# Periods of the rescaling in the second cross attention, and the order of the first one's prologue

### What does this kernel compute?

```python
# first: 16 heads of 16, with a mask
scores = jnp.einsum('bhqd,bhkd->bhqk', q, k) / np.sqrt(D_K)
scores = jnp.where(mask == 0, -1e12, scores)
weights = jax.nn.softmax(scores, axis=-1)
out = jnp.einsum('bhqk,bhkd->bhqd', weights, v)
...
# second: 16 heads of 64; keys and values are both context @ Wm, beside those of x itself
mem = _split_heads(memories @ Wm)
k = jnp.concatenate([k, mem], axis=2)
v = jnp.concatenate([v, mem], axis=2)
attn = jax.nn.softmax(jnp.einsum('bhid,bhjd->bhij', q, k) * scale, axis=-1)
out = jnp.einsum('bhij,bhjd->bhid', attn, v)
```

### Which lines change?

Three edits. In `L1` the factors are made and transposed one period later (ScalarE's exponential in period 3 of eight instead of 2, transpose and multiplication in 4 instead of 3), and the sums are added in period 5 instead of 6; `L0` keeps its periods. In the prologue of `L0` the context of block 0 stands ahead of the query's projection, and the first seven projected tiles stand ahead of the query's transposes. Three clearings move from VectorE to GpSimd, and the load of the second block's mask waits until the first is converted.

```diff
-        self.added_at = 6 if kept else 5
+        self.added_at = 5
+        self.factors_at = 4 if kept else 3
...
-        factors = [("factors", h // 8 - 1)] if h % 8 == 3 and not (kind == "first" and h == 3) else []
+        factors = [("factors", h // 8 - 1)] if h % 8 == self.factors_at and not (kind == "first" and h < 8) else []
...
-                    if kind != "first":
+                    if kind == "first":
+                        sp.wait_ge(mask_ready, 1)
+                    else:
                         sp.wait_ge(L0.negmax, b * HEADS)
-                        sp.sem_inc(sp_asked, 1)
+                    sp.sem_inc(sp_asked, 1)
                     mask_load(b + 1, (m + 1) % 3)
...
+            pool.memset(bk16[:, :], 0.0)
+            pool.memset(qx[:, 0:2048], 0.0)
+            pool.memset(O[:, :], 0.0).then_inc(stage("x0.cleared"), 1)
             after(pool, "headmask")
             mask_convert(0, 0)
...
-                if h % 8 == 2 and not (kind == "first" and h == 2):
+                if h % 8 == L.factors_at - 1 and not (kind == "first" and h < 8):
...
             layernorm("x0", X[:, :], xn[:, :])
-            take("x0.xT", xT[:, :, :], ps_ring[:, 0:D].rearrange("p (c n) -> p c n", c=DC))
+            take("x0.xT", xT[:, :, :], ps_s[:, 1024:1024 + D].rearrange("p (c n) -> p c n", c=DC))
+            context(L0, [(g, L0.at_first(g), i + 1) for i, g in enumerate(L0.context_groups())])
             arrived(dve, "x0")
-            after(dve, "x0.q")
-            split_weights([(w[:, :, q * P:(q + 1) * P], q * D + v * P, P)
-                           for q in range(2) for v, w in enumerate((wk0, wv0))]).then_inc(stage("x0.w16"), 1)
-
-            after(dve, "ident")
-            link(dve.memset(bk16[:, :], 0.0))
+            after(dve, "x0.cleared")
             link(dve.tensor_scalar(bk16[0:2, :], bkf[:, 0:D], WSCALE, None, ALU.mult))
...
+            split_weights([(w[:, :, q * P:(q + 1) * P], q * D + v * P, P)
+                           for q in range(2) for v, w in enumerate((wk0, wv0))]).then_inc(stage("x0.w16"), 1)
+            after(dve, "x0.q")
             link(dve.tensor_tensor(qn[:, 0:D], ps_o[:, 0:D], rows[:, BQ0, :], ALU.add))
...
-            link(dve.memset(qx[:, 0:2048], 0.0))
...
-            link(ins)
-            dve.memset(O[:, :], 0.0).then_inc(stage("x0.qx"), 1)
+            ins.then_inc(stage("x0.qx"), 1)
+            first_values(L0, range(TILES))
             after(dve, "x0.qxT")
...
             after(pe, "ident")
-            turn_norm("x0.xT", "x0.xn", xn)
+            after(pe, "x0.xn")
+            turn(xn, ps_s[:, 1024:1024 + D], DC).then_inc(stage("x0.xT"), 1)
+            pe.wait_ge(L0.ctx_in, 16)
+            for g in L0.context_groups():
+                context(L0, g, L0.at_first(g))
             arrived(pe, "x0")
             after(pe, "x0.xT.sb")
             project(ps_o[:, 0:D], lambda c: xT[:, c, :], lambda c: wq0[:, c, :]).then_inc(stage("x0.q"), 1)
+            out_of_ring(L0, [L0.at_first(c) for c in L0.last_in_banks(L0.context_groups())])
+            after(pe, "ones16")
+            after(pe, "x0.bk")
+            after(pe, "x0.w16")
+            first_values(L0, range(TILES))
             after(pe, "x0.qx")
...
             after(pe, "x0.q16")
-            after(pe, "x0.w16")
-            after(pe, "x0.bk")
-            after(pe, "ones16")
             cross(L0)
```

More of the change, by code:

```diff
@@ L1072, in cross @@
             def cross(L):
-                context(L, [(g, L.at_first(g), i + 1) for i, g in enumerate(L.context_groups())])
-                if not L.crossbar:
-                    first_values(L, range(TILES))
                 for t in range(L.ahead):
@@ L1216, in _ @@
                                           op0=ALU.mult, op1=ALU.subtract))
+            after(dve, "ident")
             link(dve.tensor_scalar(bkf[:, 2 * D:3 * D], bk16[0:2, :], ident[0:2, 0:1], None, ALU.mult))
@@ L1630, in cross @@
             def cross(L):
[L1631 to L1637, removed]
                 for t in range(L.ahead):
```

### What does the profiler show before the change?

One profiled execution on the slowest core, in us unless ns is written; L12 is line 12 of the kernel. 1 busy time (PEld: TensorE's weight loads), 2 busy tenths in 40 slices (PEclk: granted clock), 3 DMA queues, 4 the chain that ended last, 5 costly groups with the idle time before them and its releaser, 6 DMA issues.

```text
span 1616.2 us, 43393 instructions
## 1 busy us (share of the span) xinstructions
PE 1427.8 (88%) x17233; PEld 955.3 (59%) x17233; DVE 1173.2 (73%) x2624; ACT 1053.6 (65%) x2152; POOL 790.1 (49%) x749
## 2 busy tenths in 40 slices
PE   4888888888888866989999999999999999975899
PEld 2666666666666545864555555555555555554788
DVE  4798999989999856447777777777777777764443
ACT  1788888888888733546666666666666666651465
POOL 2688888888888830004444444444444444440000
PEclk9999999999999967999999999999999999996899
DMA  7599999999989873928888989899988989872596
GB/s 212 112 193 182 181 178 180 187 182 183 182 180 177 149 199 117 310 38 172 161 156 151 173 155 167 156 154 168 167 159 148 174 156 166 147 137 74 181 338 214
DMA packets 736508, 275.35 MB, mean 170 GB/s; under 512 B 667994, under 2 KB 725812, under 8 KB 736052
## 3 DMA queue, kind: packets, MB, share of 16 engines
q1 hardware_dynamic: 736308, 272.59, 81.9%
HBM read 92.57 MB, written 12.98 MB: 65 GB/s over the span
## 4 chain that ended last, share of the span: by engine, by line
PE 55%; DVE 16%; ACT 12%; issue 12%; DMA 2%; POOL 1%; SPq 1%; DVEq 0%; ACTq 0%; POOLq 0%
PE ps_ring L1490 13%; PE ps_o L1567 11%; PE ps_s L1530 5%; PE ps_o L1701 5%; DVE probsT L993 5%; PE ps_s L1538 3%; PE ps_s L1673 3%; DVE vals L993 3%; ACT vals L802 2%; PE ps_ring L1441 2%; PE ps_o L1441 2%; ACT kT L829 2%; DVE kT L1007 2%; DVE O L1061 2%; ACT probs L829 2%
## 5 line engine op out<-in xcount | busy, mean ns | idle before, releaser
L1490 PE MATMUL ps_ring<-w,ctxT 128*128 128x512 f16 (+1 forms) x1842 | 361.3, 333 | 18.9 <-DVE kT L1007 15.1
L1020 DVE CUSTOM_DVE_ANT_0 masked_s<-ps_s,pad,neg 128x896 f32<-128x896 f32 x224 | 256.8, 1147 | 78.7 <-issue 57.0
L1490 PEld LDWEIGHTS ps_ring<-w,ctxT 128*128 128x128 f16 x1842 | 160.6, 98 | 171.1 <-DVE kT L1007 26.4
L829 ACT ACTIVATE probs<-masked_s,neg 128x896 f32<-128x896 f32 x224 | 234.1, 1045 | 3.1 <-DVE neg L1020 2.7
L737 POOL CAST expert_w<-probs 128x896 f16<-128x896 f32 x112 | 104.2, 930 | 249.3 <-ACT probs L829 249.0
L802 ACT ACTIVATE vals<-ps_ring 128x256 f16<-128x256 f32 (+1 forms) x248 | 117.5, 474 | 164.7 <-PE ps_ring L1490 138.0
L739 POOL TENSOR_TENSOR expert_w<-probs,expert_w 128x896 f16<-128x896 f32 x112 | 212.1, 1894 | 9.0
L993 DVE SCALAR_TENSOR_TENSOR vals<-ps_ring,vals 128x256 f16<-128x256 f32 (+1 forms) x248 | 133.4, 538 | 69.9 <-ACT vals L802 69.0
L1567 PEld LDWEIGHTS ps_o<-probsT,vals 128*32 128x32 f16 (+1 forms) x6160 | 133.3, 104 | 55.3 <-issue 45.9
L1567 PE MATMUL ps_o<-probsT,vals 128*32 128x128 f16 (+1 forms) x6160 | 154.3, 222 | 13.0 <-DVE O L1061 6.2
L993 DVE SCALAR_TENSOR_TENSOR probsT<-ps_ring,probsT 128x384 f16<-128x384 f32 (+1 forms) x224 | 135.8, 616 | 7.8 <-ACT probsT L802 6.9
(11 more groups left out here) (359 smaller groups left out, 2834.2 us busy)
## 6 DMA issues: line engine op xcount, KB each, us to landing
expert_w<-in_L_ffn_W_dram SPq DMA_DIRECT2D x32, 1024.0 KB, 6.1
third<-in_ctx_dram SPq DMA_DIRECT2D x14, 896.0 KB, 6.2
kept_ctxT<-ctxT SPq DMA_DIRECT2D x14, 896.0 KB, 4.9
expert_w<-in_L_ffn_W_in_dram SPq DMA_DIRECT2D x8, 1024.0 KB, 6.6
expert_w<-in_L_ffn_W_out_dram SPq DMA_DIRECT2D x8, 1024.0 KB, 7.2
ctxT<-kept_ctxT SPq DMA_DIRECT2D x14, 512.0 KB, 5.3
ctxT<-kept_ctxT SPq DMA_DIRECT2D x14, 384.0 KB, 4.2
probsT<-expert_w SPq DMA_TRANSPOSE x168, 4.5
```

Of the source, the lines that this page charges most:

```text
L829: act.activation(whole(L, k), masked_s[:, k % 2, :], ACT.Exp, bias=neg[:, m if h >= 0 else (m + 2) % 3, k:k + 1], scale=-1.0, accum_out=ro ...
L1020: dve.tensor_tensor_reduce(masked_s[:, n, :], ps_s[:, 1024 * n:1024 * n + BLK], added, 1.0 if L.masked else -1.0, neg[:, (m + 2) % 3, h:h ...
L1490: ins = pe.matmul(dst, ctxT[:, x, c, t * P:(t + 1) * P], w16[:, c, y, half * w:(half + 1) * w], start=i == 0, stop=i == len(passes) - 1 an ...
```

### How fast was the old version?

| what | value |
|---|---|
| time, median of 3 runs (lowest to highest) | 1616.23 us (1612.14 to 1617.9) |
| the profiled execution's own time | 1618.04 us |
| its span in the trace | 1616.2 us |
| PE busy | 1427.8 us (88%) |
| DVE busy | 1173.2 us (73%) |
| ACT busy | 1053.6 us (65%) |
| POOL busy | 790.1 us (49%) |
| DMA queue q1, share of 16 engines | 81.9% |

### What happened to the run time?

Run time went down by 2.8%.

| what | before | after |
|---|---|---|
| time, median of 4 runs each (lowest to highest) | 1616.64 us (1612.14 to 1617.9) | 1570.34 us (1567.79 to 1571.51) |
| ratio, with its 95% interval | | 0.9716 (0.9694 to 0.9739) |
| the profiled execution's own time | 1618.04 us | 1567.79 us |
| its span in the trace | 1616.2 us | 1566.0 us |

What follows compares the result with a forecast made beforehand. TensorE was taken to bound the second cross attention, busy 652.15 of 680 us. From 1616 us, 20 us there and 9 us in the prologue were subtracted, giving 1587 us, 8 times in 10 between 1577 and 1601 us.

Steps and rivals of the forecast that it cites:

- 20 us for the first: Second cross attention: of 27.7 us of TensorE waits around the rescaling, about 20 us were expected back.
- 9 us for the second: Prologue: TensorE idles 15 us for weights and VectorE's query work; 9 us were expected back, all on the path.
- about 20 of 27.7 us back, the rest for waits that move: Second cross attention: 19.3 us of transpose waits and 8.4 us of addition waits, about 20 us back, the rest moving elsewhere.
- The places that it feared: Second cross attention: period 5's probability transposes claiming banks VectorE's longer period 4 frees, and DMA engines already 0.89 busy.
- The 19.3 us: Second cross attention, period 3: factors' transposes wait for VectorE to free a ring bank, 19.3 us over 26 halves.
- The feared way to the other side: Second cross attention, period 5: addition waits for the product, delaying the maximum about 1 us per half; 1633 us, called unlikely.
- a pause of VectorE takes the addition up: Second cross attention: the addition, one period sooner, falls into a gap where VectorE waits for ScalarE's half of the next tile.
- let the tiles into the gap only partly: Prologue: tiles fit only partly into TensorE's 9.48 us gap for VectorE's query work, as VectorE still splits the weights first.

### Why was the prediction right in direction and too small?

Forecast were 1587 us, between 1577 and 1601 us; measured were 1570.34 us (ratio 0.9716, interval 0.9694 to 0.9739). The direction held, and so did both mechanisms: TensorE's waits in the second cross attention, and its idle time in the prologue. The two terms, 20 us for the first and 9 us for the second, were each too small. By the edits made one at a time they measured 33.0 us (24.3 and 8.7) and 14.4 us.

**The main cause** of the 46.3 us is the factors' transpose in the second cross attention. A block has sixteen periods, one for each head, in two halves of eight; in period 3 of a half the transpose was the fourth group that claimed a bank in a ring of three, and so it waited until VectorE had emptied the bank of that period's tile. With the factors alone one period later the kernel took 1592.45 us against 1616.71 us, 24.3 us less. With only the transpose and the multiplication moved, and ScalarE's exponential left in place, it took 1595.48 us against 1615.72 us, 20.2 us less, and in the traces the second attention took as long as with both moved, 685.9 against 686.1 us, where it had taken 710.5 us. So it is the place of the transpose that counts, and not the exponential's; that it waited for the bank is what the trace of before shows, where each of the 26 waits ends at VectorE's work on that bank. A ring with a fourth bank was not tried.

**The step that failed: "about 20 of 27.7 us back, the rest for waits that move".** The forecast added up the waits of the rescaling to 27.7 us, 19.3 us ahead of the transposes and 8.4 us ahead of the product that follows the addition of the sums, and took off 7.7 us for waits that would only move. No wait moved. The places that it feared were free: in period 5 the two transposes behind the factors start after the same 0.23 us as before, and with the DMA engines busy 0.97 instead of 0.89 of the time, the longest new wait for a transfer is one of 2.1 us, behind the last maximum of the attention.

**The price of a wait was mis-sized too.** The 19.3 us are 0.74 us for each of 26 transposes, read from the matmuls' waits. The weight loads of the same transposes had stood still 0.94 us each, and 26 times 0.94 is 24.4 us; the single edit brought 24.3 us. By TensorE's periods it is the same: period 3 fell by 1.37 us, the 0.94 us and 0.42 us of loads, and period 4, which took on the loads, rose by 0.44 us.

**The addition of the sums.** Its 8.4 us of waits came back whole: with only the sums added one period sooner the kernel took 1607.98 us against 1616.71 us, 8.7 us less. The feared way to the other side, that VectorE waits for the product of period 5 and delays the maximum behind it, did not occur: the product ends at 1075.06 us of the trace and VectorE begins to add at 1075.73 us, when its own queue comes to it. As the prediction had said, a pause of VectorE takes the addition up; the pause fell from 0.87 to 0.33 us.

**The prologue** was put at 9 us; alone it brought 14.4 us (1602.29 against 1616.71 us), 12.3 us of it by the start of the second block in the traces. Where the other 2 us lie is open; first maxima of one and the same prologue differ by up to 2.3 us between traces. Two things were sized too small. The forecast did not take off the clearings that VectorE no longer does (0.17, 0.91 and 0.91 us, all in its chain of work up to the query's transposes): with the context alone ahead of the query, the query's transposes start at 19.62 us instead of 22.51 us. That these 2.9 us are for the most part the clearings is read from VectorE's timeline; no run moved the clearings by themselves. And the forecast let the tiles into the gap only partly: with the context alone ahead of the query the kernel took 1607.26 us and the first maximum came 8.8 us sooner, already about the 9 us of the whole term; the tiles ahead too brought it forward by another 4.1 us, and the kernel to 1602.29 us.

**The parts add up**: 24.3 + 8.7 + 14.4 = 47.4 us by single edits, 46.3 us by the change whole. The edits act on different waits, and neither of the two in the second attention needs the other.

### What carries over to other kernels?

Where one engine is busy 96% of a stretch and its few waits all have one neighbour, count the claims that a period makes on its ring of buffers: here the group that came as one claim more than there are buffers waited in every round, 0.94 us in each half block, and in a period with fewer claims it waited no more. Price such a wait by the idle time of all the queues that take part, the weight loads too (0.94 us here, against 0.74 us for the matmuls), and discount it only by a new wait that the rows name. When work moves from one engine to another to shorten a chain, look at what the second engine then runs beside: here GpSimd's clearings made an instruction of VectorE 2 us longer.

### What did the runs show of the hardware that was not expected?

**GpSimd's clearings hold up a VectorE instruction.** VectorE's normalisation of 128x256 fp32 values took 2.44 us beside them and 0.41 us in the kernel before, and 0.43 us with the clearings done ahead of it. In the two other kernels with the clearings beside it, it took 2.44 and 2.42 us. It began in the record of after at 4.28 us and ended at 6.72 us, just after the second of the two long clearings (5.62 + 0.95 = 6.57 us).

The Trainium skill, "SBUF — State Buffer", section "Who interferes with whom", says that VectorE in its two-port modes, which `tensor_scalar` can enter, and GpSimd share a pair of ports, and that whoever issues first has it for the whole instruction while "the other fully blocks". The trace agrees that the instruction is held up, 2.44 us against 0.41 us; that it ran in a two-port mode no row here shows. The trace shows besides that it lasted through two clearings in a row, the second of which began after it. It ended 0.15 us after the second, less than the 0.41 us that it takes alone, so by these records some of its work was done before (GpSimd's spans in the profile are rough).

**The granted clock fell after one wait and not after its like.** In the first block TensorE waits 2.46 us for VectorE in the kernels of before and after alike. In after, the microseconds from 38 to 41, behind it, were granted half the clock, 1.2 of 2.4 GHz. Windows of after (start:end, its us, the engines' busy us, then the granted clock and the DMA's share):

```profile
35.00:38.00 3.00, 0.54 (x10) 0.36 (x11) 2.06 (x7) 2.99 (x6) 0.67 (x1) 0.99 0.01 3
38.00:41.00 3.00, 3.00 (x24) 2.24 (x19) 1.63 (x4) 0.53 (x3) 2.91 (x3) 0.50 0.00 0
```

The same two stretches with the clearings first, where the wait is 2.47 us:

```profile
34.00:37.00 3.00, 0.53 (x4) 0.10 (x1) 2.06 (x7) 2.99 (x5) 0.36 (x1) 1.00 0.00 0
37.00:40.00 3.00, 3.00 (x36) 2.45 (x36) 2.31 (x5) 1.85 (x5) 2.91 (x3) 1.00 0.01 3
```

That period of the block took 4.74 us at the lower clock, and 3.41 us in the kernel before and with the clearings first: 1.3 us of the prologue's gain, given back there in this execution. All eight traces have this wait, 2.46 or 2.47 us; the clock fell to 0.50 behind it in three. Beside after these are the prologue alone (3.84 us for the period) and the factors alone, with the old prologue (3.81 us), where two microseconds behind the wait read:

```profile
53.00:55.00 2.00, 2.00 (x10) 1.28 (x9) 1.43 (x3) 1.56 (x3) 1.92 (x2) 0.50 0.43 83
```

So the new prologue is not what it takes. Why the clock fell in three and not in the others, these runs do not show.
